# A vision tower with routed experts on one core: token weights loaded first, expert weights packed later, two left-over expert groups moved

**Profile.** How to read it: one execution, slowest core, us unless ns; L and a number is a source line. 1 busy time by engine, 2 the same in 40 slices (tenths; PEclk the granted TensorE clock), 3 DMA queues, 4 the chain that set the end, 5 groups by cost and what they waited for, 6 DMA issues and landing times.

```text
span 4256.1 us, 75865 instructions
## 1 busy us (share of the span) xinstructions
PE 3784.6 (89%) x26016; PEld 2311.6 (54%) x26016; DVE 3498.1 (82%) x5758; ACT 2878.9 (68%) x5917; POOL 1341.1 (32%) x1066
## 2 busy tenths in 40 slices
PE   2898989989899998989999898998989899898975
PEld 1564646556464554646555464655646465564655
DVE  3797979889797988979798897979879798897962
ACT  1776858677685867768586685857768586776842
POOL 1030524224152431415233151422405142241435
PEclk9999999999999999999999999999999999999975
DMA  5200302103030220303012030200303021020001
GB/s 83 31 22 9 57 23 52 33 11 57 16 61 23 41 42 9 60 16 55 20 30 45 4 57 14 54 20 7 56 9 54 14 43 26 5 51 14 19 23 29
DMA packets 175398, 137.78 MB, mean 32 GB/s; under 512 B 78703, under 2 KB 153659, under 8 KB 175032
## 3 DMA queue, kind: packets, MB, share of 16 engines
q0 software_dynamic: 44560, 79.86, 10.6%
q1 hardware_dynamic: 130472, 53.08, 5.2%
HBM read 91.60 MB, written 60.40 MB: 36 GB/s over the span
## 4 chain that ended last, share of the span: by engine, by line
PE 52%; DVE 28%; issue 9%; ACT 8%; SPq 1%; POOL 1%; DMA 0%; DVEq 0%; POOLq 0%; ACTq 0%
PE ps L734 17%; PE ps L697 15%; DVE att L1388 7%; PE ps L576 5%; DVE att L1386 5%; PE ps L590 3%; PE ps L674 3%; PE ps L662 2%; PE ps L754 2%; ACT att L982 2%; PE ps L605 2%; DVE flat L1135 2%; ACT th L878 2%; DVE st L1099 1%; ACT att L979 1%
## 5 line engine op out<-in xcount | busy, mean ns | idle before, releaser
L1388 DVE TENSOR_TENSOR att<-att 128x785 f16<-128x785 f32 x1600 | 1550.3, 977 | 145.1 <-ACT att L982 81.6
L982 ACT ACTIVATE att<-ps 128x785 f32<-128x785 f32 x1600 | 1325.9, 831 | 311.9 <-PE ps L697 263.1
L734 PE MATMUL ps<-att,v 128*128 128x393 f16 (+1 forms) x6400 | 1348.1, 333 | 35.7 <-ACT ctxT L971 17.5
L697 PE MATMUL ps<-kA 128*128 128x393 f16 (+1 forms) x3200 | 1057.5, 330 | 34.3 <-ACT att L982 18.5
L697 PE MATMUL ps<-kB,kA 128*128 128x393 f16 (+1 forms) x3200 | 1057.9, 331 | 0.0
L537 POOL DMA_INDIRECT out_dram<-fo,fidx x560 | 700.1, 1250 | 1063.3 <-DVE fo L1434 789.8
L525 POOL DMA_INDIRECT expert_records<-rec,slot x400 | 479.7, 1199 | 1230.6 <-DVE slot L1299 1113.6
L734 PEld LDWEIGHTS ps<-att,v 128*128 128x128 f16 x6400 | 586.3, 98 | 455.6 <-DVE att L1388 56.5
L1386 DVE CAST att<-att 128x785 f16<-128x785 f32 x1008 | 590.5, 586 | 84.0 <-ACT att L982 46.2
L979 ACT ACTIVATE att<-ps 128x785 f16<-128x785 f32 x592 | 492.1, 831 | 162.1 <-PE ps L697 157.3
L697 PEld LDWEIGHTS ps<-kA 128*128 128x128 f16 x3200 | 312.2, 98 | 307.3 <-ACT att L982 50.1
(11 more groups left out here) (192 smaller groups left out, 3655.6 us busy)
## 6 DMA issues: line engine op xcount, KB each, us to landing
frec<-expert_records SPq DMA_DIRECT2D x70, 528.0 KB, 3.9
xpa<-in_x_dram POOLq DMA_DIRECT2D x32, 784.0 KB
xpb<-in_x_dram POOLq DMA_DIRECT2D x32, 784.0 KB
out_dram<-rec SPq DMA_DIRECT2D x16, 768.0 KB
out_dram<-fo,fidx POOLq DMA_INDIRECT x560
expert_records<-rec,slot POOLq DMA_INDIRECT x400
expert_records<-fillrec POOLq DMA_DIRECT2D x1, 2112.0 KB, 17.8
flat<-in_L_ffn_w_dram SPq DMA_DIRECT2D x2, 512.0 KB
```

Source lines behind the costliest of these rows:

```text
L697: last = nc.tensor.matmul(dst, kA[:, P * m:P * m + P], keys[:, u * UQ + off:u * UQ + off + n], start=keys is kA, stop=keys is kB)
L734: last = nc.tensor.matmul(dst, v3[:, m, 0:2 * D], part[:, k % HR, off:off + n], start=m == 0 and part is eh, stop=m == NT - 1 and part is el)
L982: nc.scalar.activation(e32[:, g % ER, :], pair(2 * (g % 2)), ACT.Exp, scale=float(D) ** -0.5, accum_out=rs[:, m, u:u + 1]).then_inc(s_exp, 1)
L1388: nc.vector.tensor_tensor(el[:, g % HR, :], e32[:, g % ER, :], eh[:, g % HR, :], ALU.subtract).then_inc(s_el, 1)
```

**Starting point.**

| | before |
|---|---|
| median of 3 runs | 4272.29 us |
| the profiled execution's own time | 4257.85 us |
| its span in the profile | 4256.1 us |
| granted TensorE clock, mean | 0.95 |
| busy: PE, PEld | 3784.6 us (89%), 2311.6 us (54%) |
| busy: DVE, ACT, POOL | 3498.1 us (82%), 2878.9 us (68%), 1341.1 us (32%) |
| chain that ended last, by engine | PE 52%, DVE 28%, issue 9%, ACT 8% |

**Computes.**

```python
t = unfold3x3(x)                                   # [B, 3136, 576]
h1 = relu(t @ W1 + b1); s = sigmoid(h1 @ W2 + b2)
h = (t * s) @ W3 + b3                              # [B, 3136, 64]
h = concat([cls_tok, h], axis=1)                   # 3137 tokens per image
n = layernorm(h); h = h + softmax(n @ n.T / 8) @ n
x = layernorm(h).reshape(B * 3137, 64)             # all images share the experts
idx = argmax(softmax(x @ gate_w + gate_b)); prb = the largest probability
pos = how many earlier tokens chose the same expert; kept = pos < CAP
y = (relu(x @ w1[idx] + b1[idx]) @ w2[idx] + b2[idx]) * prb * kept   # 8 experts, 64 -> 256 -> 64
out = h + nan_to_num(y)
```

**Patch.** The loads are split in two: the token weights (`s_wt`) come first, `W1` and `W3` straight into their packed tiles by four transfers each; the expert and router weights (`s_w`) follow. VectorE packs `w2p` and `b2c` in 8 instructions, scales `w3p`, and releases TensorE and ScalarE. Most zeroing comes after that. The expert weights are packed in seven parts behind the products 3 to 9 of the first mix, from `att` and `kA` instead of `flat`. GpSimd zeroes only the borders of the padded images and issues image 0 first, then the filling of the records and the constants. At the end, group (0, 0) of the six runs on each engine between the second normalization and the router, group (0, 1) behind the counting; `place_shift`, which gives the tiles' experts, moves ahead of them. The groups' results go to bank 2 and each of their tiles gets one extra matmul of 512 columns into bank 6, which nothing reads.

```diff
@@ SyncE
+            def load_taps(dst, src):
+                load(dst[0:C, 0:3, :], src[:, 0:3, :])
+                load(dst[C:P, 0:3, :], src[:, 3:6, :])
+                load(dst[0:C, 3:KT, :], src[:, 6:TAPS:2, :])
+                load(dst[C:P, 3:KT - 1, :], src[:, 7:8, :])
+            load_taps(w1p, w1v)
             for a in range(2):
-                load(w1f[C * a:C * a + C, :, :], w1v)
...
+            load_taps(w3p, w3v)
             load(b3r[:, :], b3.partition_broadcast(P))
             load(clsr, cls_tok.rearrange("a b d -> (a b) d"))
-            for kt, (ka, kb) in enumerate(PAIRS):
-                load(w3p[0:C, kt, :], w3v[:, ka, :])
...
-                load(fw1f[D * a:D * a + D, :]...
+                load_later(fw1f[D * a:D * a + D, :]...
...
-                    load(fb1c[:, :, f], fb1[:, P * f:P * f + P].rearrange("e p -> p e"))
+                    load_later(fb1c[:, :, f], fb1[:, P * f:P * f + P].rearrange("e p -> p e"))
@@ GpSimd
+            for t in (xpa, xpb):
+                for rows, cols in ((slice(0, 1), slice(0, PW)), (slice(H, PH), slice(0, PW)),
+                                   (slice(0, PH), slice(0, 1)), (slice(0, PH), slice(W, PW))):
+                    link(nc.gpsimd.memset(t[:, rows, cols], 0.0))
+            load_image(0)
             link(nc.gpsimd.memset(fillrec[:, :], 0.0))
...
-            for t, v in ((xpa, 0.0), (xpb, 0.0)):
-                link(nc.gpsimd.memset(t[:, :, :], v))
...
-            load_image(0)
@@ TensorE
-            def last_experts(p):
-                for r in range(2):
-                    ...
-                        result(B, p, r, t, experts[t])
+            def last_group(p, r):
+                experts = turn_records(B, p, r)
+                hidden(B, p, r, 0, experts[0], LAST_FH_BANK[0])
+                for t in range(GT):
+                    if t + 1 < GT:
+                        hidden(B, p, r, t + 1, experts[t + 1], LAST_FH_BANK[(t + 1) % 2])
+                    nc.tensor.matmul(bank(BUSY_BANK), kA[:, 0:P], kA[:, 0:512], start=True, stop=True)
+                    result(B, p, r, t, experts[t], LAST_FY_BANK)
@@ TensorE, mix
                     if post and c == 0:
                         fold_context(b)
+                    if post and not tok and c == 0:
+                        last_group(0, 0)
...
+                if not tok:
+                    last_group(0, 1)
...
-            for p in range(0, 3):
-                last_experts(p)
+            for p in range(1, 3):
+                for r in range(2):
+                    last_group(p, r)
@@ VectorE
-            dve.wait_ge(s_w, 16 * N_LOADS)
+            dve.wait_ge(s_wt, 16 * TOKEN_LOADS)
...
+            nc.vector.tensor_scalar(w3p[:, :, :], w3p[:, :, :], 0.5, None, ALU.mult).then_inc(s_wp, 1)
...
+            def expert_weights(part):
+                if part == 0:
+                    dve.wait_ge(s_cst, 1)
+                    dve.wait_ge(s_w, 16 * OTHER_LOADS)
+                    ...
+                if part < WP:
+                    w = part
+                    link(nc.vector.tensor_copy(fw1[:, w, :], fw1f))
+                    if w + 1 < WP:
+                        link(nc.vector.tensor_tensor(fw1f, fw1f, fw1[:, w, :], ALU.subtract))
+                elif part < 2 * WP:
+                    ...
+                else:
+                    nc.vector.tensor_copy(st[:, 0, 0:1], b3r[:, 0:1]).then_inc(s_we, 1)
@@ VectorE, mix
                 def then(n):
+                    if not post and 3 <= n < 4 + 2 * WP:
+                        expert_weights(n - 3)
...
                     for some in pieces.values():
+                        if choose in some:
+                            placec.at(b)
+                            place_shift(b)
+                            last_group(0, 0)
                         for piece in some:
                             piece(b)
```

More of the change, by code:

```diff
@@ L188, in vit_block_kernel @@
         LAST_FH_BANK = (0, 1)
+        LAST_FY_BANK = 2
+        BUSY_BANK = 6
         w1p = sb("w1p", [P, KT, C])
@@ L290, in vit_block_kernel @@
                 flat[:, 1700:1700 + (NT - 16) * D].rearrange("p (t d) -> p t d", d=D))
-        w1f = flat[:, 0:TAPS * C].rearrange("p (k o) -> p k o", k=TAPS)
         w2f = flat[:, 600:600 + TAPS * C]
@@ L296, in vit_block_kernel @@
         clsr = flat[0:1, 1220:1220 + C]
[L297 to L305, removed]
+        fw1f = att[:, 2200:2200 + E * FF]
+        fb2f = att[0:WP, 4300:4300 + E * D]
+        fb2b = att[0:WP, 4820:4820 + E * D // 2].bitcast(BF16)
+        fb2s = kA[0:WP, 0:2 * E * D].bitcast(F32)
+        gwf = att[:, 5100:5100 + E]
+        assert 2 * NT * D <= 3200 and 2200 >= NT * D + 8 * D and 5100 + E <= ER * UQ + 2 * HALF
+        assert LATE + 16 * D <= FLAT
+        s_wt = sem("token_weights_loaded")
+        s_w = sem("other_weights_loaded")
         s_cst = sem("constants_made")
-        s_wp = sem("weights_packed")
-        s_border = sem("borders_zeroed")
+        s_wp = sem("token_weights_packed")
+        s_we = sem("expert_weights_packed")
         s_fill = sem("records_filled")
@@ L376, in vit_block_kernel @@
         block = ctx.enter_context(nc.Block())
-        N_LOADS = 10 + 2 * KT - 1 + 3 + 6
+        TOKEN_LOADS = 4 + 2 * 3 + 4 + 2
+        OTHER_LOADS = 2 + 1 + 1 + 2 + 1 + NF
         @block.sync
         def _(sp):
-            n = [0]
+            n = [0, 0]
             sp.sem_inc(s_base, FROM)
@@ L386, in load, with load_later @@
                 n[0] += 1
+                sp.dma_start(dst, src).then_inc(s_wt, 16)
+            def load_later(dst, src):
+                n[1] += 1
                 sp.dma_start(dst, src).then_inc(s_w, 16)
@@ L391, in _ @@
             b2v = b2.rearrange("(c k) -> c k", k=TAPS)
+            def load_taps(dst, src):
[4 more added lines that the diff above has]
+            load_taps(w1p, w1v)
             for a in range(2):
-                load(w1f[C * a:C * a + C, :, :], w1v)
-                load(b2f[C * a:C * a + C, :], b2v)
                 load(b1c[C * a:C * a + C, :], b1.rearrange("(c a) -> c a", a=1))
                 load(w2f[C * a:C * a + C, :], W2)
+                load(b2f[C * a:C * a + C, :], b2v)
+            load_taps(w3p, w3v)
             load(b3r[:, :], b3.partition_broadcast(P))
             load(clsr, cls_tok.rearrange("a b d -> (a b) d"))
-            for kt, (ka, kb) in enumerate(PAIRS):
-                load(w3p[0:C, kt, :], w3v[:, ka, :])
-                if kb is not None:
-                    load(w3p[C:P, kt, :], w3v[:, kb, :])
             for a in range(2):
-                load(gwf[D * a:D * a + D, :], gate_w)
-            load(gbr[:, :], gate_b.partition_broadcast(P))
-            load(fb2f, fb2.rearrange("e d -> (e d)").partition_broadcast(WP))
+                load_later(gwf[D * a:D * a + D, :], gate_w)
+            load_later(gbr[:, :], gate_b.partition_broadcast(P))
+            load_later(fb2f, fb2.rearrange("e d -> (e d)").partition_broadcast(WP))
             for a in range(2):
-                load(fw1f[D * a:D * a + D, :].rearrange("p (e f) -> p e f", e=E), w1.rearrange("e d f -> d e f"))
-            load(fw2[:, :].rearrange("p (e d) -> p e d", d=D), w2.rearrange("e (f p) d -> p (e f) d", p=P))
+                load_later(fw1f[D * a:D * a + D, :].rearrange("p (e f) -> p e f", e=E), w1.rearrange("e d f -> d e f"))
+            load_later(fw2[:, :].rearrange("p (e d) -> p e d", d=D), w2.rearrange("e (f p) d -> p (e f) d", p=P))
             with nc.allow_non_contiguous_dma("8 KB of biases, one column each"):
                 for f in range(NF):
-                    load(fb1c[:, :, f], fb1[:, P * f:P * f + P].rearrange("e p -> p e"))
-            assert n[0] == N_LOADS, n
+                    load_later(fb1c[:, :, f], fb1[:, P * f:P * f + P].rearrange("e p -> p e"))
+            assert n == [TOKEN_LOADS, OTHER_LOADS], n
             def write_rows(b):
@@ L459, in _, with load_image, next_image @@
             pool.sem_inc(f_free, FROM2)
+            def load_image(b):
+                img = x[bass.ds(b, 1), :, :, :].rearrange("a c h w -> (a c) h w")
+                for dst in (xpa[0:C, 1:1 + H, 1:1 + W], xpa[C:P, 0:H, 1:1 + W],
+                            xpb[0:C, 1:1 + H, 1:1 + W], xpb[C:P, 1:1 + H, 0:W]):
+                    pool.dma_start(dst, img).then_inc(s_pad, 16)
+            def next_image(b):
+                pool.wait_ge(s_prod, b * (NCP * KT) + NCP * KT)
+                load_image(b + 1)
+            for t in (xpa, xpb):
[3 more added lines that the diff above has]
+            load_image(0)
             link(nc.gpsimd.memset(fillrec[:, :], 0.0))
@@ L464, in _ @@
                            fillrec[:, :].unsqueeze(1).broadcast_to([P, FT, REC])).then_inc(s_fill, 16)
-            for t, v in ((xpa, 0.0), (xpb, 0.0)):
-                link(nc.gpsimd.memset(t[:, :, :], v))
-            pool.sem_inc(s_border, 1)
             for t, v in ((ident, 0.0), (fold, 0.0), (tri, 1.0), (valid, 1.0),
@@ L494, in _ @@
```

(89 more changed lines are left out.)

**Estimate beforehand.** The prediction took the start (first convolution waiting for VectorE's packing) and the tail (GpSimd's record scatter) as what matters. Start -39, packing +4 and tail +9 summed to -26 us, giving 4246 us, range 4230 to 4266.

**Effect.** New time over old: 0.9949, so faster.

The kernel after takes 4248.18 us (median of 14 runs, 4240.61 to 4251.32); the kernel before, in 14 runs beside it, 4268.66 us (4252.14 to 4276.04). The ratio is 0.9949, with a 95% interval of 0.9941 to 0.9957: 20.5 us, or 0.5%, faster.

A forecast was written before the change was run, and what follows sets the result against it.

The forecast's parts named there:

- The start gains 39 us: Kernel start: token weights ready near 27 us, image landing near 34 us, so the first convolution starts 39 us earlier.
- Packing between the products costs 4 us, because VectorE has slack there: First mix: 15 us of expert packing moved between the first products, where VectorE has slack, charged at 4 us.
- The group ahead of the router delays the scatter by 13 us: Tail: a 13.6 us group between second normalization and router delays choice and record scatter by about 13 us.
- The extra matmuls give 4 us back: Tail: filler matmuls raise the 0.50 clock in half the last groups, saving about 1 us net each, 4 in all.
- Between the start and the tail the order is unchanged, so an earlier start shifts everything: Images between start and tail: same order, so the earlier start moves everything forward; no gain or loss charged there.
- The way to slower, about 4297 us: Whole kernel: image still near 54 us, packing costs 15 us, half-clock fillers lengthen the tail 29 us; slower given 0.05.

**Why the prediction was nearly right.**

The main cause of the gain is the earlier start: the first convolution runs at 35.1 instead of 73.1 us, and with the start alone changed the kernel took 4243.48 beside 4266.1 us, the whole gain of the change and 2 us more.

- *The start gains 39 us.* Right in size: 38.0. Its reason was half right. The forecast had the token weights ready near 27 us and let the image, near 34, release the convolution. In the trace the weights did: the sixteen token loads were issued by 11.2 us, not in some 20, but the last, issued at 10.78, was landed only at 31.28, because the DMA engines were full with the image, and packing took 3.8 us more; the image had been moved by 31 us. Counting the issue times alone left the landing out; that it came out even, since the image's time had been taken for the limit, is luck.
- *Packing between the products costs 4 us, because VectorE has slack there.* Mis-sized: it costs about 9. First convolution to first scores went from 58.0 to 67.9 us, and without the packing it was 57.7; from the last convolution matmul to the first scores it was 42.3 to 42.5 us in every run with the packing there and 33.0 to 33.1 without. VectorE had been busy 4.70 and 5.96 of 10 us there, so some 9 of 20 us were free, but the 15 us of packing fall between seven successive products, and VectorE then is busy 9.6 to 9.8 of 10 us; TensorE starves to 4.29 of 10 us, and its granted clock falls to 0.75.
- *The group ahead of the router delays the scatter by 13 us.* Right: 12.0 us at the scatter's start, counted from the last context fold, TensorE's first work after the last attention (59.2 against 47.2); with both groups behind the counting the end came 12.7 us sooner, and the kernel at 4231.33 us is the fastest of all with the full work.
- *The extra matmuls give 4 us back.* Mis-sized: 9.3 us (182.0 without, 172.7 with). The forecast let the clock rise in half of the groups. It rose in most of their time, to 0.91 from 0.50 in stretches of 18 and 30 us, and the four last groups took 51.5 instead of 59.1 us (4166.69 to 4218.15, before 4171.85 to 4230.92). So the end lost 3.1 us, not 9. The Trainium skill, on the page "TensorE: Matmul & The Clock Gate", section "Part 1: The HAM clock gate", says that the throttled state is the default and that activity releases it. The trace agrees in part: with one added matmul per tile that nothing reads, the last groups ran at 0.91, without it at 0.61 and 0.60, but a TensorE busy 27.58 of 30 us in the kernel before had stayed at 0.50.
- *Between the start and the tail the order is unchanged, so an earlier start shifts everything.* This step failed. The four other stages sum to -25.7 us (-38.0, +9.9, -0.7, +3.1), against -26 forecast, and that is luck: the first mix lost 5.9 us more than forecast and the tail 5.9 less. 20.5 were measured, so what is left for the 15 images between is 5 us given back in the medians; it was 12.6 in the two profiled runs (that of the kernel before had seven images of the shorter period and lies, with 4257.85 us, near the low end of its 14 times).
- *The way to slower, about 4297 us,* did not come about: the image was moved by 31 us and not near 54, the packing cost 9 us of its 15, and the added matmuls raised the clock. Its 29 us for the tail come out as 30 by its own terms (13, and 3.4 for each of five groups).

The failed step shows in an image's own clock. From one context fold to the next an image takes about 249.5 us or 252.6. Two stretches at the same place of an image, 20 to 50 us from its fold, both from the trace of the kernel before (PE, PEld, DVE, ACT, POOL, PEclk, DMA share, GB/s):

```profile
1845.00:1875.00 30.00, 23.09 (x136) 12.00 (x137) 20.81 (x44) 14.37 (x20) 3.49 (x1) 0.94 0.00 1
2851.00:2881.00 30.00, 24.43 (x109) 13.04 (x111) 18.54 (x31) 12.74 (x17) 3.21 (x1) 0.72 0.00 0
```

and one group of tap-logit matmuls over the whole of the same two images (duration in ns, min/median/max):

```profile
L590 PE MATMUL ps<-h,w2p x40: 489/489/593, 1834.0 to 2067.8; 64*128 64x392 f32 x40
```

```profile
L590 PE MATMUL ps<-h,w2p x40: 489/530/1019, 2839.9 to 3078.1; 64*128 64x392 f32 x40
```

The first image takes 248.3 us, the second 252.6. The granted clock falls in both images' mixes, but in the slow image longer, and there it hits the tap matmuls, some of which take up to 1019 ns instead of 489. Eight kernels were profiled in all, the two and six that change one thing each. In the 15 images, the three without packing between the products took 3754.4, 3762.0 and 3772.2 us, the five with it 3774.6 to 3781.5. Starting the same kernel 28 us later left it at 3781.4, so the moment of the start is not the cause. From run to run the clock goes with the time as well: in the kernel after its mean is 0.951 in the shortest run (4240.61 us) and 0.947 in the longest (4251.32). That the clock drop in the packed first mix brings the images into the longer period sooner fits these eight traces (it came to stay from the first or the fourth image on with the packing, and from the fifth, the eighth or not at all without it) but wasn't isolated: the run that took the packing away also had zero expert weights. The cause stays open.

**What to carry to other kernels.**

Work that is moved into "slack" has to be compared with the slack of the very steps it is put between: 15 us in seven steps in a row were the bottleneck there. Before left-over work is moved, ask what hid it: the two groups ran free beside a 33 us scatter on another engine, and moving one ahead of that scatter's inputs cost 12 us that an unrelated gain covered. An earlier start is worth its full time only if the rest keeps its pace, so compare the period of the loop in both traces.

**What the runs showed of the hardware that had not been expected.**

- One matmul of 512 columns per tile, 0.38 us each at the fast clock, held the granted clock of the last groups at 0.91; with the same work less that matmul it was 0.60. TensorE was already busy 27.58 of 30 us in the kernel before, at a clock of 0.50.
- The same loop body takes about 249.5 or 252.6 us with the length of the clock's fall in it. In seven of eight traces it stays at 252.6, to within 0.2 us, from some image on (the last period, 245.4 us, apart); without the packing it went back to 249.5. Over the eight traces the 15 images take 3754.4 to 3781.5 us, a spread of 27 us; the 14 runs of the kernel before spread over 24 us.
- A load issued at 10.78 us landed 20 us later when an image of 3.2 MB (four transfers of 784 KB in rows of 224 bytes) stood in front, with the DMA engines full at 147 to 162 GB/s; GpSimd's next transfer, after 21.56 us without a row, went out at the same time, 31.23 us.
